# Turning the two half-precision parts of a layer's rows with one transposing transfer in a four-layer graph network

**Trace summary.** One profiled execution on the slowest core, in us unless ns is written; L12 is line 12 of the kernel. 1 busy time (PEld: TensorE's weight loads), 2 busy tenths in 40 slices (PEclk: granted clock), 3 DMA queues, 4 the chain that ended last, 5 costly groups with the idle time before them and its releaser, 6 DMA issues.

```text
span 1319.9 us, 33581 instructions
## 1 busy us (share of the span) xinstructions
PE 1173.3 (89%) x10261; PEld 842.5 (64%) x10261; DVE 1102.7 (84%) x4720; ACT 1110.5 (84%) x3673; POOL 980.7 (74%) x1259
## 2 busy tenths in 40 slices
PE   3589999999999999999999999999999999997653
PEld 1356766776677766776767766766667766765421
DVE  4347899999999999999999999999999999987742
ACT  3248999999999999999999999999999999988732
POOL 2357788888888888888888888888888888876521
PEclk7789999999999999999999999999999999999875
DMA  4145555566555655565555665566555565555210
GB/s 125 34 128 144 136 131 132 149 161 153 134 137 128 157 139 135 145 161 154 136 135 128 154 142 133 144 160 157 135 135 130 152 146 136 137 129 129 65 33 32
DMA packets 314211, 172.54 MB, mean 131 GB/s; under 512 B 213296, under 2 KB 297520, under 8 KB 314032
## 3 DMA queue, kind: packets, MB, share of 16 engines
q1 hardware_dynamic: 314032, 170.39, 51.8%
HBM read 69.67 MB, written 50.33 MB: 91 GB/s over the span
## 4 chain that ended last, share of the span: by engine, by line
PE 35%; ACT 34%; DVE 11%; issue 10%; POOL 7%; DMA 2%; SPq 1%; POOLq 0%; ACTq 0%; DVEq 0%
PE R L476 19%; ACT h L701 14%; ACT probs L773 9%; PE PT L559 4%; PE R L612 4%; PE O L476 3%; ACT att L808 3%; DVE att2b L1066 3%; ACT hp L689 2%; POOL rstd L1227 2%; POOL h_part_high L1241 2%; DVE attT_low L1030 2%; DMA hT_low<-h_part_low 1%; PE R L607 1%; ACT t_high L695 1%
## 5 line engine op out<-in xcount | busy, mean ns | idle before, releaser
L773 ACT ACTIVATE probs<-scores,negmax 128x128 f32<-128x128 f32 x1024 | 397.4, 397 | 47.3 <-DVE negmax L1011 47.3
L1313 POOL TENSOR_TENSOR probs<-probs,rsums 128x512 f32<-128x512 f32 x256 | 267.9, 1047 | 42.5 <-DVE rsums L1021 42.5
L701 ACT ACTIVATE h<-x,shift,rstd 128x256 f32<-128x256 f32 x512 | 265.0, 592 | 35.9 <-POOL shift L1229 35.9
L1011 DVE CUSTOM_DVE_ANT_0 scores<-S,mask 128x128 f32<-128x128 f32 x1024 | 234.4, 286 | 7.7 <-PE S L550 2.9
L1243 POOL TENSOR_TENSOR h_part_low<-h,h_part_high 128x1024 f16<-128x1024 f32 x96 | 205.0, 2135 | 5.4
L773 ACT ACTIVATION_READ_ACCUMULATOR probs<-scores,negmax 128x1 f32 x1024 | 201.3, 197 | 0.0
L925 DVE BATCH_NORM_STATS2 stats<-x 128x6 f32<-128x256 f32 x512 | 185.2, 415 | 9.5 <-DMA x<-in_x 5.1
L1241 POOL CAST h_part_high<-h 128x1024 f16<-128x1024 f32 x96 | 99.6, 1037 | 87.2 <-ACT h L701 87.2
L559 PE MATMUL PT<-ident,probs 128*128 128x128 f32 x1024 | 157.4, 276 | 6.1 <-POOL probs L1313 3.8
L559 PEld LDWEIGHTS PT<-ident,probs 128*128 128x128 f32 x1024 | 119.1, 143 | 24.7 <-issue 11.6
L1227 POOL TENSOR_TENSOR rstd<-veps,minus_half 128x4 f32<-128x4 f32 x128 | 129.6, 1012 | 0.0
(11 more groups left out here) (173 smaller groups left out, 3577.9 us busy)
## 6 DMA issues: line engine op xcount, KB each, us to landing
k_stack<-k_spill SPq DMA_DIRECT2D x192, 128.0 KB, 2.8
q_stack<-q_spill SPq DMA_DIRECT2D x192, 128.0 KB, 3.0
x<-in_x SPq DMA_DIRECT2D x32, 512.0 KB, 4.4
k_spill<-k SPq DMA_DIRECT2D x64, 256.0 KB, 3.2
q_spill<-q SPq DMA_DIRECT2D x64, 256.0 KB, 2.3
out<-x SPq DMA_DIRECT2D x32, 512.0 KB, 3.3
hT_high<-h_part_high SPq DMA_TRANSPOSE x96, 3.2
hT_low<-h_part_low SPq DMA_TRANSPOSE x96, 3.1
```

Of the source, the lines that this page charges most:

```text
L701: activation(h[n][:, b, :], x[:, b, :], ACT.Relu, bias=shift[n][:, b:b + 1], scale=rstd[n][:, b:b + 1]).then_inc(h_ready[n].sem, 1)
L773: last = activation(probs[:, u % 4, h, :], scores1[:, u % 2, h, :], ACT.Exp, scale=-1.0, bias=negmax[:, u, h:h + 1], accum_out=sums[:, u, ...
L1011: last = v.tensor_tensor_reduce(scores1[:, u % 2, h, :], S.tensor[:, h * N:(h + 1) * N], mask1[:], -1.0, BIG, ALU.add, ALU.min, negmax[:, ...
L1313: p.tensor_tensor(probs[:, u % 4, :, :], probs[:, u % 4, :, :], rsums[:, u, :].unsqueeze(2).to_broadcast([P, HQ, N]), ALU.mult)\
```

**Timings so far.**

| what | value |
|---|---|
| median of 3 runs | 1325.47 us (1319.38 to 1328.51) |
| the profiled execution | 1321.96 us, span 1319.9 us |
| TensorE busy (matmuls) | 1173.3 us, 89% |
| ScalarE busy | 1110.5 us, 84% |
| VectorE busy | 1102.7 us, 84% |
| GpSimd busy | 980.7 us, 74% |
| chain that ended last, by engine | TensorE 35%, ScalarE 34%, VectorE 11%, issue 10%, GpSimd 7%, DMA 2% |
| TensorE's waits for a landing of `hT_low` | 5.1 us in 4 waits, the longest 4.2 us |

**Computes.**

```python
h = jnp.maximum(_layernorm(x, axis=-1), 0.0)
x = x + _L0_gnn_ref(h, adj, Wq, Wk, Wv)          # rel = adj.T * (q k^T), rows of unit norm, rel @ v
h = jnp.maximum(_layernorm(x, axis=-1), 0.0)
x = x + _L1_gnn_ref(h, adj, Wq, bq, Wk, bk, ...) # attention with 8 heads, masked by adj, projection out
h = jnp.maximum(_layernorm(x, axis=-1), 0.0)
x = x + _L2_gnn_ref(h, W, a, beta, adj)          # h W; softmax over leaky_relu(s1 + s2) * adj; elu
h = jnp.maximum(_layernorm(x, axis=-1), 0.0)
x = x + _L3_gnn_ref(h, adj, adj, b)              # max over nodes of relu(adj h ...), broadcast
```

**Change tried.** The two parts of a layer become the two halves of one tile, on the side of the rows and on the turned side. One transposing transfer of 512 KB turns them both; it waits for both parts and signals one semaphore, which replaces the two. In the queue's order the one transfer of layer 2 takes the place of the low part's, behind the store and the key spill.

```diff
-        h_part = [pair(f"h{n}_part", [P, GB * D]) for n in range(3)]
+        h_parts = [sb(f"h{n}_parts", [P, 2, GB * D], F16) for n in range(3)]
+        h_part = [[parts[:, i] for i in range(2)] for parts in h_parts]
...
-        hT = [pair(f"hT{n}", [P, UNITS, N]) for n in range(3)]
+        hT_parts = [sb(f"hT{n}", [P, 2, UNITS, N], F16) for n in range(3)]
+        hT = [[parts[:, i] for i in range(2)] for parts in hT_parts]
...
-            def turn(n, g, part, bank, reads):
+            def turn(n, g, bank, reads):
 
                 if counts(reads):
                     sp.wait_ge(bank.sem, reads)
-                sp.wait_ge(part_ready[n][part].sem, part_ready[n][part].at(g, 1))
-                sp.dma_start(hT[n][part][:], h_part[n][part][:], transpose=True).then_inc(turned[n][part], 16)
+                for part in range(2):
+                    sp.wait_ge(part_ready[n][part].sem, part_ready[n][part].at(g, 1))
+                sp.dma_start(hT_parts[n][:].rearrange("p i j n -> p (i j) n"),
+                             h_parts[n][:].rearrange("p i j -> p (i j)"), transpose=True).then_inc(turned[n], 16)
...
                 turn0(g0, 0)
-                turn0(g0, 1)
                 turn1(g1, 0)
-                turn1(g1, 1)
...
                 load(i.ahead(1), 0)
-                turn2(g3, 0)
                 store(g5, 0)
                 spill_keys(g1, 0)
-                turn2(g3, 1)
+                turn2(g3, 0)
...
             def layer2(g, step):
...
                     if b == 0:
-                        for part in range(2):
-                            pe.wait_ge(turned[2][part], g.times(16, 16))
+                        pe.wait_ge(turned[2], g.times(16, 16))
```

More of the change, by code:

```diff
@@ L266, in build @@
         part_ready = [[counter(f"h{n}_{part}_ready", 1) for part in ("high", "low")] for n in range(3)]
-        turned = [[sem(f"h{n}_{part}_turned") for part in ("high", "low")] for n in range(3)]
+        turned = [sem(f"h{n}_turned") for n in range(3)]
         t0_high = counter("t0_high", C)
@@ L386, in stack_queries, with turn0, turn1, turn2 @@
                 stack(g, m, q_spill, Q_PARTS, q_stack, q_spilled, q_stacked)
-            def turn(n, g, part, bank, reads):
+            def turn(n, g, bank, reads):
                 if counts(reads):
                     sp.wait_ge(bank.sem, reads)
-                sp.wait_ge(part_ready[n][part].sem, part_ready[n][part].at(g, 1))
-                sp.dma_start(hT[n][part][:], h_part[n][part][:], transpose=True).then_inc(turned[n][part], 16)
+                for part in range(2):
+                    sp.wait_ge(part_ready[n][part].sem, part_ready[n][part].at(g, 1))
+                sp.dma_start(hT_parts[n][:].rearrange("p i j n -> p (i j) n"),
+                             h_parts[n][:].rearrange("p i j -> p (i j)"), transpose=True).then_inc(turned[n], 16)
             @for_group
-            def turn0(g, part):
-                turn(0, g, part, R0.filled, R0.filled.at(g.ahead(-1), 5))
+            def turn0(g, _):
+                turn(0, g, R0.filled, R0.filled.at(g.ahead(-1), 5))
             @for_group
-            def turn1(g, part):
-                turn(1, g, part, R1[1].filled, R1[1].filled.at(g.ahead(-1), 3))
+            def turn1(g, _):
+                turn(1, g, R1[1].filled, R1[1].filled.at(g.ahead(-1), 3))
             @for_group
-            def turn2(g, part):
-                turn(2, g, part, R2.filled, R2.filled.at(g.ahead(-1), 4))
+            def turn2(g, _):
+                turn(2, g, R2.filled, R2.filled.at(g.ahead(-1), 4))
             load(Group(0), 0)
@@ L482, in project_T @@
                 last = product(bank.tensor[:], lambda i, c: w[i][:, c, m * P:(m + 1) * P],
-                               lambda j, c: hT[n][j][:].rearrange("p (b c) n -> p c b n", c=C)[:, c])
+                               lambda j, c: hT[n][j].rearrange("p (b c) n -> p c b n", c=C)[:, c])
                 last.then_inc(bank.filled.sem, 1)
@@ L500, in layer0 @@
                     if step == 0:
-                        for part in range(2):
-                            pe.wait_ge(turned[0][part], g.times(16, 16))
+                        pe.wait_ge(turned[0], g.times(16, 16))
                     project_T(R0, g, step, A0, 0, step)
@@ L529, in keys @@
                     pe.wait_ge(const_dve, CONST_DVE)
-                for part in range(2):
-                    pe.wait_ge(turned[1][part], g.times(16, 16))
+                pe.wait_ge(turned[1], g.times(16, 16))
                 project_T(R1[m], g, 0, w1k_sb, 1, m)
@@ L1237, in split @@
                 if counts(g.times(16)):
-                    pool.wait_ge(turned[n][part], g.times(16))
+                    pool.wait_ge(turned[n], g.times(16))
                 rows_ = h[n][:].rearrange("p b d -> p (b d)")
                 if part == 0:
-                    p.tensor_copy(h_part[n][0][:], rows_).then_inc(part_ready[n][0].sem, 1)
+                    p.tensor_copy(h_part[n][0], rows_).then_inc(part_ready[n][0].sem, 1)
                 else:
-                    p.tensor_tensor(h_part[n][1][:], rows_, h_part[n][0][:], ALU.subtract)\
+                    p.tensor_tensor(h_part[n][1], rows_, h_part[n][0], ALU.subtract)\
                         .then_inc(part_ready[n][1].sem, 1)
```

**Forecast.** TensorE was taken to bound the kernel, with the landing of the turned rows deciding. Layer 2 stalls of 0.75 us in 32 groups make 24 us, of which two thirds, 16 us, get through: 1341 us, range 1323 to 1362.

**After the run.** New time over old: 1.0187, so slower.

| what | before | after |
|---|---|---|
| median | 1324.66 us (4 runs, 1319.38 to 1328.51) | 1350.98 us (4 runs, 1340.14 to 1356.49) |
| ratio | | 1.0187, 95% interval 1.0155 to 1.0219 |
| the profiled execution | 1321.96 us, span 1319.9 us | 1355.77 us, span 1354.0 us |

The kernel is 26 us slower. The profiled execution is one of the longest of its kernel, so its trace shows 34 us more of span. A round is the time from one layer 2 issue to the next. Of the 34 us, 23 lie in the 27 rounds in which the pipeline is full (37.07 us each before, 37.93 us on average after), about 8 in its filling and 3 in its draining.

A forecast was written before the change was run, and what follows sets the result against it.

The forecast's parts named there:

- What bounds the kernel and when the rows land: TensorE bounds the kernel; the joined transfer lands 4.4 us after issue, against 3.1 us for the low part, 1.3 us later.
- Layers 0 and 1 absorb the later landing, layer 2 does not: Layer 1 reads its rows many microseconds later, layer 0 has about a microsecond to spare; layer 2's TensorE begins after 3.67 us.
- The stall of layer 2: TensorE's start on layer 2's rows: about 0.75 us of stall in each of 32 groups, 24 us if nothing absorbs it.
- The share that reaches the end: ScalarE's hp eviction behind layer 2 has about 0.5 us of slack; two thirds of the stalls get through, 16 us.
- The other side: Layer 2's large transfer meets clear queues, lands within 3.7 us, nothing stalls: 1324 us; within 1% was given 0.42.

**Why the prediction was right, and where its sum was short.**

**The cause.** The change is slower, by 26 us, because it gives up an overlap that layer 2 needs. Before, layer 2's high part was turned while GpSimd was still at work on the low part, and only 256 KB were left to send when that was ready. After, 512 KB start at that moment and land 4.3 us later instead of 3.1, while TensorE comes for them about 3.8 us after the issue. With the transfers of layers 0 and 1 joined and layer 2's apart, the kernel took 1326.39 us; with layer 2 alone joined, 1346.99 us; with no transfer joined, but layer 2's high one held back until the low part was ready, 1353.25 us. With layer 2 joined and the low part ready a microsecond sooner, since half of its subtraction was left out, the time was that of the kernel before: 1324.12 us.

**What bounds the kernel and when the rows land: right.** The prediction took TensorE and the moment at which it reads the turned rows as what matters, and 4.4 us from the issue of the joined transfer to its landing. The median measured is 4.3 us.

**Layers 0 and 1 absorb the later landing, layer 2 does not: right.** With layers 0 and 1 joined the cost is at most a few thousandths (ratio 1.0022, 1.0002 to 1.0042); with layer 2 alone joined the ratio is 1.0175.

**The stall of layer 2: right in the mean, and that by luck.** The prediction put 0.75 us on each of the 32 groups of graphs. In the trace after, 29 groups wait 23.9 us in all for layer 2 (32.5 us for all layers, less three waits for layer 0 of 3.78, 4.41 and 0.43 us while the pipeline fills), which is 0.75 us on each of 32. But most wait 0.5 us, since TensorE comes about 3.8 us behind the issue and not 3.67 and the landing takes 4.3 us and not 4.4, and a few wait about 2 us, for late landings that the prediction did not have. The two errors cancel.

**The share that reaches the end: the step that was too small.** The prediction let two thirds of the stalls through, setting half a microsecond of slack at ScalarE's step behind layer 2 against a TensorE without gaps, and came to 16 us, that is 1341 us; 26 were measured. In the usual round, from one layer 2 issue to the next, 0.41 of about 0.5 us gets through, which makes 11 us in the 27 rounds with a full pipeline. The other half of what these rounds lose in the trace, 23 us in all, is in four long ones, which together are 11.6 us longer than four usual ones (3.35, 1.33, 3.29 and 3.59 us). In these the landing took 5.6 to 6.3 us. Before, the low part's longest landing was 4.5 us and TensorE's longest wait for it in a round with a full pipeline 0.38 us. A long stall can also cost more than itself: behind each of the three that lasted 2.2 to 2.5 us TensorE ran for some microseconds at a granted clock of 0.50, and those rounds are about 1.6 us longer than the stall explains; behind the one of 1.83 us the clock stayed at 1.00 and nothing was added. The length of the stall alone does not decide this: with layer 2 alone joined, a stall of 1.85 us was followed by 0.50 and one of 2.17 us was not. A sum from the median landing holds none of this.

**The other side.** The rival had the queues clear when the large transfer starts, its landing within 3.7 us, no stall, and 1324 us. The queues were clear, as it said: in the rounds whose traffic was read, nothing else moved in the microsecond before the bytes of the large one. It still took 4.3 us, since 512 KB at some 215 GB/s are 2.4 us of traffic by themselves.

The Trainium skill, page "DMA: Bandwidth & Descriptors", section "Rules for kernel authors", tells one to issue a DMA early, compute, and wait for it late, so that its fixed setup cost overlaps. This case agrees that the early issue pays, with 22 us lost where it was given up in one of three layers; what the wait had hidden here was the high part's traffic, 1.2 us of landing time. The same section of the Trainium skill advises to coalesce many small transfers, and says that under 64 KB one pays mostly overhead. The two joined here are of 256 KB each, and the issues saved, 1.2 to 1.3 us each on SyncE's queue, bought nothing: with layers 0 and 1 joined the time did not fall. With both parts late, the single transfer saved only about 0.2 us of stall over the two.

**What to carry to other kernels.**

Before two transfers are joined, ask when each one's data is ready: a joined transfer starts with the later part, and the earlier part loses whatever overlap it had. The price is read at the consumer: the time from the issue to its first read, less the landing of what would now be sent (here 3.8 less 4.3 us). Where this is negative, a consumer that is nearly always busy may pass most of it on in every round (here 0.41 of 0.5 us). Once the slack is gone, every late landing is a stall as well: here four late ones made half of the loss in the full pipeline, so a sum from medians came out too low.

**What the runs showed of the hardware that was not expected.**

A transposing transfer between SBUF tiles took 3.1 us for 256 KB and 4.3 us for 512 KB from issue to landing; the bytes of the large one moved at some 215 GB/s, with 1.2 us of silence ahead of them and about 0.7 us behind. The Trainium skill, page "DMA: Bandwidth & Descriptors", section "Latency and other measured facts", has 261 GB/s for one kernel's transposing transfers, with a non-contiguous middle dimension; the measurement here is lower and decides for this kernel.

In each of the four rounds with landings of 5.6 to 6.3 us, an instruction fetch of 0.02 MB moved on another queue (q8) 3.0 to 4.2 us behind the issue, before the landing; in the other 24, whose landings took 4.3 to 4.7 us, that queue had none before 6.0 us. With layer 2 alone joined it was the same for six landings of 5.6 to 6.1 us. This fits a fetch that delays the landing, but no run shows it as the cause: with half of the low part left out besides, five transfers had such a fetch 3.8 to 4.0 us behind the issue and landed after 4.5 to 4.7 us, and one without it landed after 5.2 us.

TensorE's granted clock fell to 0.50 after single stalls of 2.24 to 2.52 us in an otherwise dense stream, and was back at 1.00 some 4 us later; with layer 2 alone joined it fell after one of 1.85 us and stayed at 1.00 after one of 2.17 us. The Trainium skill, page "TensorE: Matmul & The Clock Gate", section "Part 1: The HAM clock gate", says that the gate passes either half or all of the pulses; the rows agree, with 0.50 in the stretch that lies wholly behind the stall and 1.00 ahead of it.
